# Self-attention maxima over 1024 columns in two banks, transposed scores in two single banks, exponentials of 512 columns

## The edit

One step of the first pass is now a whole tile of 128 queries by 1024 keys: two matmuls of 512 columns into two neighbouring banks, and one maximum over both. Two such pairs of banks (2 and 3, 4 and 5) alternate. The transposed scores have banks 0 and 1 only, one for each half of the queries; each half has its own matmul, its own signals and its own exponential of 512 columns. TensorE makes the first half's scores, then the steps of the first pass, then the second half's scores. The maximum over the two halves of a row (m1) goes. The pieces of weight work and the parts of the maxima are placed anew among the steps, of which there are half as many; their number is the same.

```diff
--- before.py
+++ after.py
@@ -82,7 +82,8 @@
         self.name, self.key_tiles, self.key_len = name, key_tiles, key_len
         self.groups = groups
         self.KT = len(key_tiles)
-        self.steps = 2 * NT if key_len > 512 else NT // 2
+        self.steps = NT if key_len > 512 else NT // 2
+        self.halves = 2 if key_len > 512 else 1
         self.rows = 2 * groups
         self.pass1_ready = sem(f"{name}_pass1_ready")
         self.pass1_free = sem(f"{name}_pass1_free")
@@ -106,9 +107,9 @@
 def piece_steps(units, i):
 
     if units > NB:
-        return ((), *8 * [(1, 7, 13)], (0, 0, 1, 1, 2, 2, 7, 10, 13), *3 * [(1, 7, 10, 13)], (1, 7, 13),
-                (0, 0, 0, 0, 1, 1, 2, 2), ())[i]
-    return (range(1, 24, 2), (*range(12), 12, 12, 13, 13, 14, 14), (*range(8), *10 * [LATER]), ())[i]
+        return ((), *8 * [(0, 3, 6)], (0, 0, 0, 0, 1, 1, 3, 5, 6), *3 * [(0, 3, 5, 6)], (0, 3, 6),
+                (0, 0, 0, 0, 0, 0, 1, 1), ())[i]
+    return (range(12), (*range(6), *range(6), 6, 6, 6, 6, 7, 7), (*range(4), *range(4), *10 * [LATER]), ())[i]
 
 
 def pass1_schedule(at, n):
@@ -120,11 +121,13 @@
     first, todo = todo[:ahead * at.steps], todo[ahead * at.steps:]
     windows = []
     for i in range(n):
-        per = at.steps // at.KT
+        per = [at.steps // at.KT] * at.KT
         if at.KT > 2 and i == 0:
-            per += per // 2
-        windows.append([todo[kt * per:(kt + 1) * per] for kt in range(at.KT)])
-        todo = todo[at.KT * per:]
+            per = [2 - kt % 2 for kt in range(at.KT)]
+        windows.append([])
+        for k in per:
+            windows[-1].append(todo[:k])
+            todo = todo[k:]
     return first, windows
 
 
@@ -279,7 +282,6 @@
         identf = sb("identf", [P, P])
         mx = sb("mx", [P, 2, NT, 2])
         mx4 = sb("mx4", [P, 4, NT])
-        m1 = sb("m1", [P, NT])
         mparts = sb("mparts", [P, 2, NT, MR], BF16)
         rec = sb("rec", [P, 2, NT])
         stats = sb("stats", [P, NT, 6])
@@ -816,8 +818,8 @@
         @block.scalar
         def _(act):
 
-            act.sem_inc(at_self.exp_done, 2)
-            act.sem_inc(at_vip.exp_done, 2)
+            for s in (at_self, at_vip):
+                act.sem_inc(s.exp_done, 2)
             act.sem_inc(st_qkv.tk_free, 1)
             for s in (st_q2, st_q3):
                 act.sem_inc(s.tq_free_act, 2)
@@ -895,6 +897,13 @@
                 def exp(n, j, kt):
                     k0, kn = at.key_tiles[kt]
                     slot = (j * KT + kt) % 4
+                    if at.halves == 2:
+                        for half in range(2):
+                            act.wait_ge(at.scores_ready, 2 * (n * KT + kt) + half + 1)
+                            act.wait_ge(at.pv_done, n * KT + kt + 1)
+                            act.activation(probs[0:kn, slot, half * 512:(half + 1) * 512], ps[0:kn, half, :],
+                                           ACT.Exp).then_inc(at.exp_done, 1)
+                        return
                     act.wait_ge(at.scores_ready, n * KT + kt + 1)
 
                     act.wait_ge(at.pv_done, n * KT + kt + 1)
@@ -1142,9 +1151,10 @@
                 def pass1(i, step):
                     pe.wait_ge(at.pass1_free, (n0 + i) * NP1 + step + 1)
                     if at.key_len == S:
-                        (h, t), half = units[i].tile(step // 2), step % 2
-                        ins = pe.matmul(bank(4 + step % 2), qstk[0:SK, h, t * P:(t + 1) * P],
-                                        kk[0:SK, h, half * 512:(half + 1) * 512], start=True, stop=True)
+                        h, t = units[i].tile(step)
+                        for half in range(2):
+                            ins = pe.matmul(bank(2 + 2 * (step % 2) + half), qstk[0:SK, h, t * P:(t + 1) * P],
+                                            kk[0:SK, h, half * 512:(half + 1) * 512], start=True, stop=True)
                     else:
                         for k in range(2):
                             h, t = units[i].tile(2 * step + k)
@@ -1159,6 +1169,17 @@
                         ins = pe.transpose(bank_bf(7, at.rows)[:, t * P:(t + 1) * P],
                                            mparts[:, i % 2, t, 0:at.rows], ident[:, :])
                     ins.then_inc(at.rows_ready, 1)
+
+                def half_scores(i, kt, half):
+
+                    k0, kn = at.key_tiles[kt]
+                    pe.wait_ge(at.exp_done, 2 * ((n0 + i) * KT + kt) + half + 1)
+                    for q in range(2 * half, 2 * half + 2, 2 if units[i].all_tokens else 1):
+                        h, q0 = units[i].block(q)
+                        w = 2 * SQ if units[i].all_tokens else SQ
+                        ins = pe.matmul(ps[0:kn, half, (q % 2) * SQ:(q % 2) * SQ + w], kk[0:SK, h, k0:k0 + kn],
+                                        qstk[0:SK, h, q0:q0 + w], start=True, stop=True)
+                    ins.then_inc(at.scores_ready, 1)
 
                 def scores(i, kt):
                     k0, kn = at.key_tiles[kt]
@@ -1179,7 +1200,7 @@
                     if kt == 0:
 
                         pe.wait_ge(at.ot_ready, n + 1)
-                    pe.wait_ge(at.exp_done, n * KT + kt + 3)
+                    pe.wait_ge(at.exp_done, at.halves * (n * KT + kt + 1) + 2)
                     o0 = 256 * kt if at.groups == 2 else 0
                     first = at.groups == 2 or kt == 0
                     for q in range(NB):
@@ -1201,13 +1222,21 @@
                     n = n0 + i
                     for kt in range(KT):
                         steps = schedule[i][kt]
-                        for u, st in steps[:len(steps) // 2]:
-                            pass1(u, st)
-                        if kt == 0:
-                            pe.wait_ge(at.rows_done, n + 1)
-                        scores(i, kt)
-                        for u, st in steps[len(steps) // 2:]:
-                            pass1(u, st)
+                        if KT > 2:
+                            if kt == 0:
+                                pe.wait_ge(at.rows_done, n + 1)
+                            half_scores(i, kt, 0)
+                            for u, st in steps:
+                                pass1(u, st)
+                            half_scores(i, kt, 1)
+                        else:
+                            for u, st in steps[:len(steps) // 2]:
+                                pass1(u, st)
+                            if kt == 0:
+                                pe.wait_ge(at.rows_done, n + 1)
+                            scores(i, kt)
+                            for u, st in steps[len(steps) // 2:]:
+                                pass1(u, st)
                         if kt:
                             products(i, kt - 1)
                         elif before:
@@ -1366,7 +1395,7 @@
                 pe.wait_ge(st_qkv.v_done, g0 + NT + 2)
                 attend(at_self, unit_base[l], self_units[l], kstk, values_flat)
 
-                pe.wait_ge(at_self.exp_done, (unit_base[l] + UNITS[l]) * at_self.KT + 2)
+                pe.wait_ge(at_self.exp_done, 2 * (unit_base[l] + UNITS[l]) * at_self.KT + 2)
                 pe.wait_ge(at_self.a_done, unit_base[l] + UNITS[l] + 2)
                 transpose_weights(l, range(NA, NG), 1)
                 for k in (1, 2):
@@ -1795,11 +1824,12 @@
                 ahead = units_ahead(at)
 
                 def pass1(n, j, i):
-                    src = ps[:, 4 + i % 2, :]
                     dve.wait_ge(at.pass1_ready, n * NP1 + i + 1)
                     if at is at_self:
-                        dve.tensor_reduce(mx[:, j, i // 2, i % 2:i % 2 + 1], src, AX.X, ALU.max).then_inc(at.pass1_free, 1)
+                        src = dims(ps[:, 2 + 2 * (i % 2):4 + 2 * (i % 2), :], "p a n -> p (a n)")
+                        dve.tensor_reduce(mx[:, j, i, 0:1], src, AX.X, ALU.max).then_inc(at.pass1_free, 1)
                         return
+                    src = ps[:, 4 + i % 2, :]
                     two = dims(src, "p (k n) -> p k n", k=2)
                     for k, (k0, kn) in enumerate(at.key_tiles):
                         ins = dve.tensor_reduce(mx[:, j, 2 * i:2 * i + 2, k], two[:, :, k0:k0 + kn], AX.X, ALU.max)
@@ -1808,16 +1838,11 @@
                 def part(j, k, after=None):
 
 
-                    if at is at_self:
-                        srcs = [m1[:, :]]
-                    else:
-                        srcs = [mx[:, j, :, k] for k in range(at.groups)]
+                    srcs = [mx[:, j, :, k] for k in range(at.groups)]
                     if after is None:
                         dve.drain()
                     else:
                         dve.wait_ge(at.pass1_free, after + 2)
-                    if k == 0 and at is at_self:
-                        dve.tensor_tensor(m1[:, :], mx[:, j, :, 0], mx[:, j, :, 1], ALU.max)
                     if k == 1:
                         for g, src in enumerate(srcs):
```

(11 more changed lines are left out.)

## The program it belongs to

```python
B, N, T, C, H, FF = (2, 256, 75, 288, 16, 1152)
D = C // H

def attn(q, k, v, mask=None):
    logits = jnp.einsum('bqhd,bkhd->bhqk', q, k) / jnp.sqrt(jnp.asarray(q.shape[-1], q.dtype))
    if mask is not None:
        logits = logits + mask
    p = jax.nn.softmax(logits, axis=-1)
    o = jnp.einsum('bhqk,bkhd->bqhd', p, v)
    return o.reshape(o.shape[0], o.shape[1], -1)
```

## Where the time went without the edit

| what | value |
|---|---|
| median of 2 runs | 968.97 us (968.0 to 969.93) |
| the profiled execution's own time | 968.78 us |
| its span | 967.0 us |
| TensorE matmul, busy | 713.9 us (74%) |
| VectorE, busy | 706.8 us (73%) |
| ScalarE, busy | 525.6 us (54%) |
| maxima of 512 columns (line 1801), VectorE | 320 of 681 ns, 210.7 us; idle before them 24.9 us |
| exponentials (line 901), ScalarE | 176 of 1023 ns in the mean, 179.8 us; idle before them 80.4 us |
| first-pass matmuls (line 1146), TensorE | 320, 132.4 us; idle before them 17.3 us |
| share of the chain of waits: maxima (line 1801) | 6% |
| share of the chain of waits: lines 1187, 1146, 1171 of TensorE | 7%, 6%, 6% |

### Profiler output for the unedited kernel

How to read it: one execution, slowest core, us unless ns; L and a number is a source line. 1 busy time by engine, 2 the same in 40 slices (tenths; PEclk the granted TensorE clock), 3 DMA queues, 4 the chain that set the end, 5 groups by cost and what they waited for, 6 DMA issues and landing times.

```text
span 967.0 us, 14221 instructions; the slowest of 8 cores (961.1 to 967.0 us)
## 1 busy us (share of the span) xinstructions
PE 713.9 (74%) x5288; PEld 386.1 (40%) x5288; DVE 706.8 (73%) x1571; ACT 525.6 (54%) x653; POOL 297.0 (31%) x291
## 2 busy tenths in 40 slices
PE   0366799999989976867776266656788677678877
PEld 0245323333323243645554124435233445355645
DVE  6868688888999658778975869755798665564452
ACT  4746257777657752746864236646256445244543
POOL 4856000000630308025852645445007313100000
PEclk9998599999999966557987558858599667776969
DMA  8100400000000030030010000210000400301000
GB/s 233 40 1 1 110 1 2 1 1 1 1 1 1 1 105 1 1 82 1 1 48 10 11 26 14 89 58 1 1 1 2 117 31 1 94 12 34 1 1 13
DMA packets 13926, 27.83 MB, mean 29 GB/s; under 512 B 834, under 2 KB 10018, under 8 KB 13602
## 3 DMA queue, kind: packets, MB, share of 16 engines
q1 hardware_dynamic: 13858, 26.93, 10.5%
HBM read 26.61 MB, written 0.32 MB: 28 GB/s over the span
## 4 chain that ended last, share of the span: by engine, by line
PE 41%; DVE 32%; ACT 6%; DVEq 6%; issue 5%; POOL 5%; POOLq 3%; DMA 1%; ACTq 0%
PE ps L1187 7%; PE ps L1146 6%; DVE mx L1801 6%; PE ps L1171 6%; PE ps L1106 4%; PE ps L1098 3%; DVE arena L1906 2%; DVE mx L1909 2%; PE ps L1262 2%; PE ps L1159 2%; POOL xs L672 2%; DVE q L1697 1%; DVE attn L1989 1%; DVE attn L1725 1%; POOL stk L761 1%
## 5 line engine op out<-in xcount | busy, mean ns | idle before, releaser
L1801 DVE TENSOR_REDUCE mx<-ps 128x1 f32<-128x512 f32 x320 | 210.7, 681 | 24.9 <-PE ps L1146 22.1
L901 ACT ACTIVATE work<-ps 128x1024 f32<-128x1024 f32 (+2 forms) x176 | 179.8, 1023 | 80.4 <-PE ps L1171 78.8
L1146 PE MATMUL ps<-arena 112*128 112x512 bf16 x320 | 132.4, 418 | 17.3 <-DVE mx L1801 13.5
L1187 PE MATMUL ps<-work,values 128*32 128x256 f32 (+2 forms) x1344 | 109.1, 397 | 1.9 <-ACT work L901 1.3
L1171 PE MATMUL ps<-arena 112*128 112x512 bf16 (+3 forms) x416 | 103.3, 347 | 1.9 <-ACT arena L913 1.9
L1106 PE MATMUL ps<-ident,stk 128*112 128x128 bf16 x640 | 63.1, 278 | 42.7 <-DVE stk L1732 28.6
L1098 PE MATMUL ps<-weights,work 96*128 96x288 bf16 (+5 forms) x276 | 77.2, 446 | 17.0 <-DVE arena L2073 10.5
L1106 PEld LDWEIGHTS ps<-ident,stk 128*112 128x112 bf16 x640 | 57.4, 180 | 53.4 <-DVE stk L1732 36.4
L1146 PEld LDWEIGHTS ps<-arena 112*128 112x128 bf16 x320 | 31.3, 98 | 105.2 <-DVE mx L1801 86.5
L778 POOL TENSOR_TENSOR arena<-arena,mx 128x1232 f32<-128x1232 f32 x20 | 45.1, 2256 | 91.1 <-DVE mx L1909 90.6
L913 ACT ACTIVATE arena<-ps 2x512 bf16<-2x512 bf16 (+2 forms) x44 | 30.6, 696 | 57.0 <-PE ps L1159 56.8
(11 more groups left out here) (218 smaller groups left out, 1430.2 us busy)
## 6 DMA issues: line engine op xcount, KB each, us to landing
arena<-in_wrows_dram SPq DMA_DIRECT2D x5, 648.0 KB, 7.1
stk<-in_wrows_dram SPq DMA_DIRECT2D x5, 648.0 KB, 8.0
bias_row<-in_bias_dram SPq DMA_DIRECT2D x2, 1584.0 KB, 12.3
arena<-in_wctxT_dram SPq DMA_DIRECT2D x2, 1296.0 KB, 9.2
sw_row<-weight_scales_dram SPq DMA_DIRECT2D x2, 864.0 KB, 5.1
weights<-in_wfc_dram SPq DMA_DIRECT2D x4, 432.0 KB, 8.8
sw_row<-weight_scales_dram SPq DMA_DIRECT2D x2, 720.0 KB, 4.4
arena<-in_wkvT_dram SPq DMA_DIRECT2D x2, 648.0 KB, 5.5
```

The costliest lines, as they stand in the source:

```text
L901: act.activation(probs[0:kn, slot, :], dims(ps[0:kn, 2 * (kt % 2):2 * (kt % 2) + 2, :], "p a n -> p (a n)"), ACT.Exp).then_inc(at.exp_done, 1)
L1146: ins = pe.matmul(bank(4 + step % 2), qstk[0:SK, h, t * P:(t + 1) * P], kk[0:SK, h, half * 512:(half + 1) * 512], start=True, stop=True)
L1187: ins = pe.matmul(ps[32 * q:32 * q + VW, 6, o0:o0 + SQ], value_columns(vals, kn, kt, units[i].block(q)[0]), probs[0:kn, slot, q * SQ:(q + ...
L1801: dve.tensor_reduce(mx[:, j, i // 2, i % 2:i % 2 + 1], src, AX.X, ALU.max).then_inc(at.pass1_free, 1)
```

## A guess before measuring

TensorE was taken to set most rounds of layer 0, VectorE to matter in lead-ins and layer 1; -6 (maxima) - 1 (small maximum) + 2.4 (last units) = about -5 us, giving 964 us, 8 times in 10 between 955 and 973 us.

## On the chip

About level: a run takes 0.49% less time than it did.

The changed kernel takes 964.29 us in the median of 40 runs, the kernel before 968.09 us in the median of 39. The ratio is 0.9951, with a 95% interval of 0.9937 to 0.9965: 4.7 us less, between 3.4 and 6.1 us. The ratios in this document compare executions in the fast state only, while the medians count all runs, also those in which one die ran slower at a lower clock; so the two medians differ by 3.8 us. The profiled execution took 965.12 us, its span is 963.3 us on core 4.

What follows compares the result with a forecast made beforehand.

Steps and rivals of the forecast that it cites:

- One fixed cost less per tile, 0.14 us, of which 6 us count: VectorE's maxima: one 1024-column reduction at 1.15 us replaces a pair, 22 us over 160 tiles, some 6 us of it counting.
- the pair's 1.34 us: VectorE's need in one 1.54 us round of layer 0; a pair of reductions was put at 1.19 to 1.34 us.
- The small maximum goes too: about 1 us: VectorE's small maximum of a row's two halves is removed, saving about 1 us.
- Those rounds keep their length: Most of layer 0's self-attention: TensorE sets each 1.54 us round and its work stays the same, so no gain there.
- the round that was read: One key tile's round in layer 0, 204.94 to 206.48 us: 1.54 us, of which VectorE needs 1.34 us.
- Scores have one buffer per half, I count no wait: Transposed scores: TensorE returns to a half about 0.5 us after its exponential ends, so single buffers cost nothing.
- the slower outcome that the prediction named, at 24 us: Single buffers make TensorE wait for ScalarE, 0.15 us in 160 rounds, about 988 us; slower by over 2%: chance 0.05.
- The last units lose 2.4 us: Each layer's last unit: two exponentials cost 1.18 us for 1.02 us with nothing beside them; 16 rounds lose 0.15 us each.

## Review

### Why the prediction was right, and where its steps were not

The forecast was 964 us, a sum of -6 us for the maxima, -1 us for the small joining maximum and +2.4 us for the last units. Measured were 964.29 us, or -4.7 us. The total was right; the terms behind it were not, and that they added up to it is luck.

**The main cause.** Self-attention got 5.4 us shorter in layer 0 (238.94 to 233.57 us) and 1.7 us in layer 1 (77.24 to 75.51 us). The largest gain that a run shows by itself is the new place of the last part of the maxima (the maxima are split into two parts that TensorE transposes): it is ready earlier, and TensorE no longer waits for it ahead of the row transposes. In the old kernel, with this part moved ahead of one maximum of 512 columns and nothing else changed, layer 0 took 235.55 us, 3.4 us less, and the kernel 966.45 us (ratio 0.9976, 0.9955 to 0.9996), about half of the 4.7 us. Layer 1 gained nothing by it. The second cause is the pairs of banks: in a lead-in, 16 maxima of 512 columns took 11.04 us from single banks in turn and 9.73 us from pairs, and the two lead-ins got 0.85 and 0.83 us shorter by that. In the first units of each layer, where VectorE has most to do, 3.0 us were won in each layer; moving the part gave 0.56 and 0.55 us of it, and no run separates the rest fully.

**"One fixed cost less per tile, 0.14 us, of which 6 us count."** The term was mis-sized. VectorE's maxima went from 210.7 to 193.7 us, or 0.11 us a tile. What of it reached the end: 0.9 us in layer 0 and 1.2 us in layer 1 between two instructions and one, and nothing in the time (with two maxima of 512 columns and nothing to join them the changed kernel took 962.04 us, a ratio of 0.9942; with one of 1024 it is 0.9951; the intervals overlap). I read the pair's 1.34 us as two full instructions in a row, and put the long one at 1.15 us; it takes 1.22 us. Back to back, 16 of 512 columns take 9.73 us and 8 of 1024 take 9.42 us, 0.04 us a tile. The lead-ins did shorten by 1.4 us each, as the forecast had it in kind, but most of that came from VectorE no longer waiting for TensorE.

**"The small maximum goes too: about 1 us."** By the old kernel's trace that is near. The joining maximum stood between two maxima there and put off the next one by 0.07 us; only in the two lead-ins and ahead of the two last units did the parts follow it directly, 1.2 us in all. With the last part moved and the joining maximum kept, ordinary units took 13.00 us, the same as without it. But its removal matters for the new order. With two maxima and a joining one right ahead of the parts, the changed kernel took 973.98 us; without the joining one 962.04 us. Self-attention alone differed by 5.0 us in layer 0 and 2.3 us in layer 1, an ordinary unit by 0.24 us.

**"Those rounds keep their length."** True for the round that was read: 1.54 us before and after. But one round in eight carries the row transposes, and I had not looked at it. There TensorE waited for the last part of the maxima, and an ordinary unit went from 13.25 to 13.00 us. In the old kernel, moving that part one step earlier and nothing else gave the same 13.00 us and 966.45 us (ratio 0.9976, 0.9955 to 0.9996). So this part of the gain needs no change of banks or instructions.

**"Scores have one buffer per half, I count no wait."** Right for the kernel as changed, whose TensorE is busy 103.72 of 104 us. It is right only together with the pairs of banks. Halved scores alone in the old kernel, with single banks for the maxima, cost 1.9% (ratio 1.0188): the slower outcome that the prediction named, at 24 us, has a counterpart of 18 us, but its cause is not copies between exponentials. It is maxima matmuls that wait for VectorE ahead of the second half of the scores.

**"The last units lose 2.4 us."** They lost 0.5 us in layer 0 and 2.4 us in layer 1, 2.9 us together. The near match is luck: the term stood for two exponentials instead of one, 0.15 us in each of 16 rounds, and in the old kernel with only the scores halved the last units grew by 0.5 us each, 1.0 us instead of 2.4. The rest, 1.9 us in layer 1, has another reason. TensorE had waited 2.60 us instead of 1.25 us for the parts, and then ran at half clock for 5.8 us.

**What the prediction did not have.** GpSimd has one instruction of 11.83 us beside unit 10 of layer 0. The small VectorE instruction that makes the parts comes while it runs, and ends with it: 6.36 us instead of 0.16 us (before, 4.69 us). TensorE idles for 6.07 us and then works at half clock. With GpSimd's instruction cut into one per row, units 10 and 11 took 26.46 us instead of 35.20 us and the changed kernel 954.4 us. In the old kernel the same cut saved 6.0 us of these two units, against 8.7 us here, but its time of 972.66 us (ratio 0.9994) does not show it. The page "SBUF — State Buffer" of the Trainium skill, section "Who interferes with whom", says of GpSimd and a VectorE instruction in a mode that uses both of its port pairs that "Whoever issues first gets the shared pair for the whole instruction". For the long instruction the trace agrees: 262.91 + 6.36 and 257.41 + 11.83 us end within 0.03 us of each other, while maxima read from PSUM, started after GpSimd's instruction and ahead of the small one, ran at their usual 1.21 to 1.23 us. For the rows of 1.17 us it does not: the small instruction ran in 0.16 us in the middle of one. That the small instruction is in such a mode, no run here shows.

**From 7 us to 4.7 us.** Self-attention got 7.1 us shorter in the two layers, the time 4.7 us. Between the two self-attentions 5 of the 8 cores needed about 335 us in the changed kernel's trace and the other three 331 us; before, two needed 335 us, five 329 us and one 332 us. Behind self-attention of layer 1, 6 of 8 cores took 212.4 to 212.5 us and two 209 us, where all took 211.0 to 211.1 us before. The same stretch of work on two cores of the changed kernel:

```profile
399.80:429.80 30.00, 21.40 (x144) 15.37 (x144) 21.52 (x41) 15.83 (x18) 6.18 (x3) 0.51 0.30 67
```

```profile
394.80:424.80 30.00, 18.25 (x167) 12.87 (x165) 26.16 (x49) 19.23 (x22) 8.97 (x4) 0.83 0.31 68
```

The granted clock is 0.51 on one and 0.83 on the other, 60 us after the end of self-attention. That the change shifted more cores to the longer kind is possible, but one trace of each kernel doesn't show it.

### What to carry to other kernels

Before a small instruction is written off as a fraction of a microsecond, look at what waits behind it. Here 0.25 us right ahead of a transposition cost 7.3 us of self-attention over 20 units, and the same instruction cost 0.07 us where a maximum stood behind it; 160 instructions saved on a busy engine were worth at most 2 us. When a change also moves small instructions, measure that move alone first: here it was about half of the gain. Time two short instructions by the spacing of their starts in a row, not by their durations, since the second hides most of its fixed cost. A long GpSimd instruction on SBUF can hold VectorE's small ones; cut by rows it took GpSimd 2.9 us more, and it made the changed kernel 9.9 us faster, twice what the change itself gave.

### What the runs showed of the hardware

- A VectorE instruction of 8 columns with one SBUF input waited for a running GpSimd instruction of 11.83 us to its very end (6.36 us). The joining maximum, with two SBUF inputs and an f32 result, was let go 0.96 us before GpSimd's record ended, on all 8 cores. Maxima from PSUM (1.21 to 1.23 us) and a reduction from SBUF (0.54 us) ran on unhindered beside it. Beside GpSimd instructions of 1.17 us the small one took 0.16 us, in the middle of one.
- Back to back, maxima of 512 columns from PSUM start 0.60 to 0.61 us apart (9.73 us for 16), though each is recorded with 0.68 us; of 1024 columns, 1.17 us apart in the mean (9.42 us for 8) at 1.22 us each.
- TensorE's granted clock fell to 0.50 (1.2 GHz) in idle stretches of 6.07, 4.27 and 2.60 us and stayed there for 5.7, 3.0 and 5.8 us of nearly full work; through an idle stretch of 1.25 us it stayed at 1.00.
